# Causal attention: values for four heads at a time from rounded weight parts kept in DRAM, the mask inside VectorE's maximum, the first keys' output product from rounded parts

## The chip, the cores and the metric

One Trainium2 chip, one of its cores. The metric is the time of one launch in device microseconds, the median of three runs; a profiled execution gives the trace.

## The reference, cut to what matters

The input is 4 batches of 512 tokens of 256 numbers. Each batch goes through an attention over 256 memory rows (8 heads, three rounds, with entmax in place of softmax), and then through a block with causal self-attention and 16 experts. Only the causal self-attention and the preparation of its weights are touched here:

```python
h = rmsnorm(x, ln1_w)
q = (h @ wq).reshape(b, s, H, HD)      # H = 16 heads of HD = 128
k = (h @ wk).reshape(b, s, H, HD)
v = (h @ wv).reshape(b, s, H, HD)
scores = jnp.einsum('bqhd,bkhd->bhqk', q, k) / np.sqrt(HD)
scores = jnp.where(causal, scores, -1e9)
attn = jax.nn.softmax(scores, axis=-1)
ao = jnp.einsum('bhqk,bkhd->bqhd', attn, v).reshape(b, s, H * HD) @ wo
x = x + ao
```

All of it is fp32. A product in plain fp32 takes several passes of TensorE. Where an operand is split into a rounded part and what the rounding left (two tiles of type F32R), three products of rounded parts replace it, each in a single pass.

## The kernel before, in words

The program is a chain of stages. Setup makes constants and folds weights. The first memory attention (batch 0) follows, then the causal attention of batch 0. A loop over batches 1 to 3 holds a memory attention, with the experts of the batch before beside it, and a causal attention. The experts of the last batch end the program. Each engine has its own queue of instructions in an order written out by hand; semaphores join them. At each stage's end the engines meet.

**The first memory attention** has six turns (three rounds, two pairs of token tiles). In a turn VectorE makes a threshold tau four times (`update`, from `second_moment`, `newton` and `hermite`, L1238 to L1314), each from sums over what ScalarE and GpSimd made with the tau before (`sweep`, L844 and L1076). The chain of small VectorE instructions that makes tau works on 128x16 tiles. On GpSimd, `chunk` (L838) puts one unit of another job between the sweeps: `Split.part` (L604) takes a 256 KB piece of the experts' gate and up weights, rounds it (L609), and subtracts (L611) to get the rest. SP loads the pieces and stores both parts in DRAM as `wgu_split` (L594), with two buffers on each side. There are 25 pieces and 25 chunks. At a turn's end the last chunk of one turn and the first of the next follow each other without a sweep between; ahead of the last turn there are three in a row.

**The causal attention** (`causal_attention`, L1467) handles one batch with all 512 tokens at once, head by head. On TensorE a head h is (L1595): queries and keys, each 128x512 into banks 4 and 5 (L1548, three products of rounded parts for each half of the 256 inputs, for the first head plain fp32 from `first_w`); values into bank 4, tile by tile in plain fp32 (L1554); the transposes of the probabilities of head h - 1 (L1582); the scores of head h into banks 0 to 3, tile t with the keys up to its own, followed by a small bf16 product that adds the mask to the tile on the diagonal (L1565, L1567); the output product of head h - 1 into bank 5 (L1592). The keys product waits until ScalarE has saved bank 5 (`o_saved`, L1540).

ScalarE saves queries and keys (L1652) and two of the three banks of transposed probabilities (L1640, L1642), makes the exponentials and their row sums (L1658), and then saves the output product (L1646), in this order. VectorE saves the values (L1680) and one bank of transposed probabilities (L1704), takes the four maxima (L1685), the reciprocal of all four row sums (L1687), and splits the query and key weights of head h + 2 with two operations (L1696, L1699). GpSimd scales the probabilities (L1509) and subtracts for the lower part of the split weights (L1514). SP loads the weights of a head, 384 KB, when the values of the head two before are done (L1500). ScalarE's queue loads wo, 2 MB, at the stage's start (L1635). The residual of the block before is made on VectorE behind head 0 (L1712).

The heads 1 to 14 stand in loops of two heads each.

## Time and profile before

| | |
|---|---|
| median of 3 runs | 2115.86 us (2114.92 to 2116.83) |
| profiled execution | 2114.01 us, span 2112.2 us |
| TensorE (PE) busy | 1895.6 us, 90% |
| VectorE (DVE) busy | 1382.7 us, 65% |
| ScalarE (ACT) busy | 1038.3 us, 49% |
| GpSimd (POOL) busy | 694.8 us, 33% |
| mean granted TensorE clock | 0.963 |

PE is TensorE's products and PEld its weight loads, which run beside them. The clock is a share of 2.4 GHz; its other level is 1.2 GHz. The first causal attention starts at 301.6 us, the others at about 789, 1283 and 1778 us. A row of the timeline gives start and length in us; in brackets stands how long the engine was idle before it and what ended that. A row with a count over 1 is several instructions of one line run together.

### The profile page before, as it was taken

Reading aid. Unit: us, or ns where it says so; the run is one execution under the profiler, and the core shown is the slowest. Engines: PE = TensorE matmul, PEld = TensorE weight load, DVE = VectorE, ACT = ScalarE, POOL = GpSimd, SP = SyncE. Lnnn points to the kernel's source line nnn. Section 1 sums busy time; section 2 is a strip of 40 time slices with the busy share of each in tenths; the row PEclk is TensorE's granted clock in tenths of the full one; section 3 lists DMA queues with packets and bytes.
Section 4 is the critical chain, followed back from the end, with each engine's and each line's share of the span. In section 5 each row is a group of like instructions: output and inputs, shape, how many; then the busy total and the mean of one; then the engine's idle time right before and its main releaser. Section 6 shows DMA issues by size and latency. Waiting matters only on the chain. (4 is left out here: it accounts for less than half of the span.)

```text
span 2112.2 us, 33120 instructions
## 1 busy us (share of the span) xinstructions
PE 1895.6 (90%) x9338; PEld 1530.3 (72%) x9338; DVE 1382.7 (65%) x3763; ACT 1038.3 (49%) x2457; POOL 694.8 (33%) x1056
## 2 busy tenths in 40 slices
PE   7666589999899989998999988999899988999898
PEld 6555467778777777777777776777677776777787
DVE  5999964444999965443899984442799995444311
ACT  2766534542666544541576653553366653554211
POOL 0544514330443414430244432331133441333022
PEclk9877789999999999999999999999999999999999
DMA  4222221101222202101222212110132222110164
GB/s 135 75 94 72 100 65 38 39 21 53 89 100 93 95 21 77 37 30 48 72 95 88 90 44 80 37 38 7 58 120 88 88 81 67 38 42 15 58 218 156
DMA packets 75842, 151.22 MB, mean 72 GB/s; under 512 B 9328, under 2 KB 36720, under 8 KB 75696
## 3 DMA queue, kind: packets, MB, share of 16 engines
q1 hardware_dynamic: 64752, 139.03, 20.2%
q10 hardware_dynamic: 10944, 10.50, 1.6%
q8 instruction: 60, 0.98, 0.2%
q14 instruction: 86, 0.70, 0.1%
HBM read 134.16 MB, written 15.34 MB: 71 GB/s over the span
## 5 line engine op out<-in xcount | busy, mean ns | idle before, releaser
L547 PE MATMUL bank<-tT_hi,wgu 128*128 128x512 f32 x800 | 290.1, 422 | 19.8 <-ACT act_g L565 10.3
L1235 DVE BATCH_NORM_STATS2 bn_True<-r_True 128x6 f32<-128x512 f32 x432 | 269.1, 693 | 3.2 <-ACT r_True L1082 3.2
L850 POOL TENSOR_SCALAR r_True<-R_True,tau_True 128x256 f32<-128x256 f32 x432 | 197.0, 475 | 179.9 <-DVE tau_True L1262 179.9
L1509 POOL TENSOR_SCALAR prob_rest<-prob_rest,rinv_rest 128x128 f32<-128x128 f32 x192 | 136.5, 726 | 294.5 <-DVE rinv_rest L1687 294.5
L530 POOL TENSOR_TENSOR act_g<-act_g,cwB 128x512 f32<-128x512 f32 x88 | 112.1, 1274 | 345.8 <-ACT act_g L565 345.8
L1082 ACT ACTIVATE r_True<-R_True,neg_tau_True 128x256 f32<-128x256 f32 x432 | 179.4, 498 | 89.4 <-DVE tau_True L1262 89.4
L905 PE MATMUL bank<-fold_G,wT_True 128*128 128x256 f32 x768 | 176.1, 382 | 26.5 <-ACT R_True L1071 17.0
L547 PEld LDWEIGHTS bank<-tT_hi,wgu 128*128 128x128 f32 x800 | 153.1, 191 | 60.1 <-DVE hidden L573 12.9
L1071 ACT ACTIVATE R_True<-bank,one_less_max_True 128x256 f32<-128x256 f32 x288 | 111.8, 471 | 162.3 <-DVE one_less_max_True L1215 162.3
L557 PE MATMUL bank<-wd,hidden 128*128 128x256 f32 x800 | 190.1, 381 | 1.2 <-DVE hidden L573 1.2
L905 PEld LDWEIGHTS bank<-fold_G,wT_True 128*128 128x128 f32 x768 | 143.1, 190 | 52.4 <-ACT R_True L1071 22.2
L557 PEld LDWEIGHTS bank<-wd,hidden 128*128 128x128 f32 x800 | 152.6, 191 | 25.2 <-issue 1.6
L547 PE MATMUL bank<-tT_lo,wgu 128*128 128x512 f32 x400 | 159.9, 400 | 0.0
L565 ACT ACTIVATE act_g<-bank 128x512 f32<-128x512 f32 x100 | 59.4, 594 | 157.5 <-PE bank L547 157.5
L573 DVE TENSOR_TENSOR hidden<-act_g,bank 128x512 f32<-128x512 f32 x100 | 68.4, 684 | 96.6 <-POOL act_g L530 89.0
L1680 DVE COPY v_rest<-bank 128x512 f32<-128x512 f32 x48 | 33.2, 691 | 149.6 <-PE bank L1554 149.6
L1658 ACT ACTIVATE prob_rest<-bank,nmax_rest 128x128 f32<-128x128 f32 x192 | 101.0, 527 | 59.3 <-DVE nmax_rest L1685 54.3
L905 PE MATMUL bank<-fold_A,hT 128*128 128x256 f32 x512 | 118.6, 389 | 12.6 <-issue 9.2
L1565 PE MATMUL bank<-kT_rest,qT_rest 128*128 128x512 f32 (+3 forms) x384 | 127.5, 454 | 0.0
L1685 DVE TENSOR_REDUCE nmax_rest<-bank 128x1 f32<-128x128 f32 x192 | 93.1, 488 | 41.1 <-PE bank L1567 41.0
L905 PEld LDWEIGHTS bank<-fold_A,hT 128*128 128x128 f32 x512 | 99.0, 195 | 28.6 <-issue 10.5
L1592 PE MATMUL bank<-probT_rest,v_rest 128*128 128x128 f32 (+3 forms) x384 | 114.1, 440 | 2.0 <-DVE probT_rest L1704 2.0
(269 smaller groups left out, 3958.1 us busy)
## 6 DMA issues: line engine op xcount, KB each, us to landing
wgu<-wgu_split SPq DMA_DIRECT2D x100, 512.0 KB, 3.4
wqkv_rest<-in_wqkv SPq DMA_DIRECT2D x45, 384.0 KB, 3.1
wgu_split<-parts SPq DMA_DIRECT2D x25, 512.0 KB, 2.9
wd<-in_wd SPq DMA_DIRECT2D x100, 128.0 KB, 3.4
cwB<-cw_dram SPq DMA_DIRECT2D x32, 256.0 KB, 3.9
whole<-in_wgu SPq DMA_DIRECT2D x25, 256.0 KB, 3.3
wo_rest<-in_wo ACTq DMA_DIRECT2D x3, 2048.0 KB, 10.8
wqkv_first<-in_wqkv SPq DMA_DIRECT2D x15, 384.0 KB, 3.0
```

The costliest lines, as they stand in the source:

```text
L530: pool.tensor_tensor(self.act_g[:, n % 2, :], self.act_g[:, n % 2, :], self.cwB[:, n % BUFS, :], ALU.mult).then_inc(m.weighted_ready, 1)
L547: last = pe.matmul(self.ps[bank[which]][:, :], self.wgu[:, n % BUFS, w, which, c, :], t[:, c, :], start=(i == 0), stop=(i == len(terms) - 1))
L557: last = pe.matmul(self.ps[4 + t // 2][:, (t % 2) * D:(t % 2 + 1) * D], self.hidden[:, n % 2, t * P:(t + 1) * P], self.wd[:, n % BUFS, :], ...
L850: last = pool.tensor_scalar(r[:, i, j, e, :], R[:, pair[i], j, e, :], BIG, tau[:, i, 2 * j + e:2 * j + e + 1], ALU.min, ALU.max)
L905: last = pe.matmul(bank[:, at:at + MN], lhsT, rhs, start=(c == 0), stop=(c == NC - 1))
L1071: last = act.activation(R[:, t, u // 2, u % 2, :], ps[score_bank(s, t, u)][:, (u % 2) * MN:(u % 2 + 1) * MN], ACT.Relu, bias=one_less_max[ ...
L1082: last = act.activation(r[:, i, j, e, :], R[:, pair[i], j, e, :], ACT.Relu, bias=neg_tau[:, pair[i], 2 * j + e:2 * j + e + 1])
L1235: dve.bn_stats(bn[:, k % 2, i, j, :], r[:, i, j, :, :].rearrange("p e n -> p n e")).then_inc(m.stats_done, 1)
L1509: pool.tensor_scalar(prob[:, t, 0:w], prob[:, t, 0:w], rinv[:, t:t + 1], 1.0, ALU.mult, ALU.mult).then_inc(m.prob_ready, 1)
L1565: pe.matmul(ps[t][:, 0:(t + 1) * P], qT[:, t * P:(t + 1) * P], kT[:, 0:(t + 1) * P], start=True, stop=False)
L1592: last = pe.matmul(ps[5][:, j * P:S], v[:, e, j, :], probT[:, row, at:at + S - j * P], start=(j == 0), stop=(j == TB - 1))
L1658: act.activation(prob[:, t, 0:w], ps[t][:, 0:w], ACT.Exp, bias=nmax[:, t:t + 1], accum_out=rowsum[:, t:t + 1]).then_inc(m.exp_done, 1)
```

## The change

- The query and key weights of all heads and the value weights are split like the experts' weights, once, in the first memory attention, and kept in DRAM in one tensor `halves`: 16 units for queries and keys, 8 for values, 25 for the experts. `chunk` now holds two units. The weights of a head are loaded as two parts, 512 KB. The splitting operations in the causal attention go, and so do the experts' waits for the stored parts; the first head's weights are loaded when all is stored.
- Values are made for four heads at once: one product block is one tile of 128 tokens by the 512 columns of a group of four heads, six products of rounded parts. Head 0 makes all four blocks of its group, behind its scores; heads 1 to 12 make one block each. The weights of a group, 1 MB, have one buffer.
- Head 0 too uses rounded parts for queries and keys. The states' rounding and its rest are made in halves.
- The queries are saved with a negative scale, so the scores have the opposite sign. No mask product is issued. VectorE adds a mask (0, or 1e30 on what is forbidden) and takes the minimum in one instruction, which also writes the masked scores back to their bank. GpSimd builds the mask tile at the start of each causal attention.
- The first 128 keys' part of the output product uses rounded parts of values and of probabilities: three products. ScalarE rounds the probabilities as it saves them; VectorE subtracts for the rest. For a group's first tile of values, VectorE rounds and subtracts.
- The reciprocals are taken tile by tile, and GpSimd waits for each. wo is loaded by SP behind head 0. The loops over heads are written out. Setup no longer makes the mask and bf16 constants.

```diff
@@ -35,6 +35,8 @@
+GROUP = 4
+PART = DC * 2 * P
@@ -42,6 +44,10 @@
+V_FROM = H
+GU_FROM = V_FROM + H // GROUP * DC
+UNITS = GU_FROM + CH
+HALF_LOADS = H // 2
...
-def load_first(sp, m, io, b):
+def load_head(sp, m, h, dst):
+    sp.dma_start(dst[:, :, :, :, :].rearrange("p s w c n -> p (s w c n)").bitcast(F32), m.halves[h]).then_inc(m.w_in[h % 2], 16)
+def load_first(sp, m, b):
+    if not (isinstance(b, int) and b == 0):
+        sp.wait_ge(m.qk_done, b * (2 * H))
+        sp.nop(nofuse=True)
+    load_head(sp, m, 0, m.first_w)
...
@@ -585,21 +585,24 @@
     def sync(self, sp):
...
+        for n in range(UNITS + 2):
             if n >= 2:
                 sp.wait_ge(m.split_done, n - 1)
...
+                sp.dma_start(m.halves[n - 2], self.parts[:, n % 2, :, :].rearrange("p s n -> p (s n)").bitcast(F32)).then_inc(m.split_stored[n % 2], 16)
+            if n < UNITS:
+                sp.dma_start(self.whole[:, n % 2, :], self.io["units"][n]).then_inc(m.whole_in[n % 2], 16)
+        sp.wait_ge(m.split_stored[0], 16 * len(range(0, UNITS, 2)))
+        sp.wait_ge(m.split_stored[1], 16 * len(range(1, UNITS, 2)))
+        load_first(sp, m, 0)
...
@@ -838,8 +841,9 @@
             def chunk(n):
                 if beside and OWN <= n < CH:
                     experts.weigh(pool, n)
-                if not beside and 0 <= n < CH:
-                    split.part(pool, n)
+                if not beside:
+                    for unit in range(2 * n, min(2 * n + 2, UNITS)):
+                        split.part(pool, unit)
...
@@ -1469,91 +1473,100 @@
+        ident = consts[0]
+        mask = tile("mask", [P, S])
+        w_odd = tile("w_odd", [P, 2, 2, DC, HD], F32R)
+        w_head = (m.first_w, w_odd)
+        wv = tile("wv", [P, DC, 2, GROUP * HD], F32R)
+        v = tile("v", [P, 2, TB - 1, GROUP * HD])
+        v_first = tile("v_first", [P, 2, 2, GROUP * HD], F32R)
+        probT_first = tile("probT_first", [P, 2, S], F32R)
+        probT = tile("probT", [P, 2, S])
+        def v_made(h):
+            return 0 if h < 0 else min(TB + h, H)
+        VALUE_BANKS = (6, 7, 4, 6)
         T_GROUPS = ((6, (0,)), (7, (1, 3)), (3, (2,)))
...
+            def load_v(group):
+                at = V_FROM + group * DC
+                sp.dma_start(wv[:, :, :, :].rearrange("p c s n -> p c (s n)").bitcast(F32),
+                             m.halves[at:at + DC].rearrange("c p n -> p c n")).then_inc(m.wv_in, 16)
+            load_v(0)
+            load_head(sp, m, 1, w_odd)
+            for h in range(H - 2):
+                sp.wait_ge(m.qk_done, b * (2 * H) + 2 * (h + 1))
+                load_head(sp, m, h + 2, w_head[h % 2])
+                made = v_made(h)
+                if made % GROUP == 0 and made < H and made > v_made(h - 1):
+                    sp.wait_ge(m.v_done, b * H + made)
+                    load_v(made // GROUP)
+                if h == 0:
+                    sp.dma_start(wo[:, :, :], io["wo"].rearrange("(h p) d -> p h d", p=P)).then_inc(m.wo_in, 16)
...
             def scale(h):
...
                 for t in range(TB):
                     w = (t + 1) * P
+                    pool.wait_ge(m.rinv_ready, b * (H * TB) + (h * TB + t + 1))
+                    pool.nop(nofuse=True)
                     pool.tensor_scalar(prob[:, t, 0:w], prob[:, t, 0:w], rinv[:, t:t + 1], 1.0, ALU.mult, ALU.mult).then_inc(m.prob_ready, 1)
...
+            pool.memset(mask[:, :], 0.0).then_inc(m.mask_step, 1)
+            pool.wait_ge(m.mask_step, b * 2 + 1)
+            pool.nop(nofuse=True)
+            pool.affine_select(out=mask[:, S - P:S], in_=mask[:, S - P:S], compare_op=ALU.is_ge, fill=1e30,
+                               base=0, pattern=[[-1, P]], channel_multiplier=1).then_inc(m.mask_step, 1)
             pool.tensor_copy(m.x_last[:, :], x_all[:, place(b) * TB + (TB - 1), :]).then_inc(m.last_kept, 1)
...
+            for h in range(H):
+                scale(h)
         @block.tensor
...
+            def queries_keys(b, h):
+                pe.wait_ge(m.w_in[h % 2], b * (16 * HALF_LOADS) + 16 * (h // 2 + 1))
+                if h == 1:
+                    pe.wait_ge(m.v_saved, b * H + 3)
+                elif h > 1:
+                    pe.wait_ge(m.v_saved, b * H + v_made(h - 1))
+                w = w_head[h % 2]
                 for which in range(2):
                     if which == 1:
                         pe.wait_ge(m.o_saved, g + 1)
...
+                    terms = [(part, hT_hi, c) for c in range(DC) for part in range(2)] + [(0, hT_lo, c) for c in range(DC)]
+                    for k, (part, states, c) in enumerate(terms):
+                        if h == 0 and which == 0 and part == 0:
+                            pe.wait_ge(m.hT_hi_ready if states is hT_hi else m.hT_lo_ready, b * DC + (c + 1))
+                        last = pe.matmul(ps[4 + which][:, :], w[:, part, which, c, :], states[:, c, :], start=(k == 0), stop=(k == len(terms) - 1))
+                    last.then_inc(m.qk_done, 1)
+            def values(b, h, n, bank):
+                group, t = n // GROUP, n % GROUP
+                pe.wait_ge(m.wv_in, b * (16 * (H // GROUP)) + 16 * (group + 1))
+                if h > 0:
+                    pe.wait_ge(m.qk_saved, (b * H + h) * 2 + 1)
+                elif n == TB - 1:
+                    pe.wait_ge(m.v_saved, b * H + 1)
+                terms = [(states, part, c) for c in range(DC) for states, part in ((hT_hi, 0), (hT_hi, 1), (hT_lo, 0))]
+                for k, (states, part, c) in enumerate(terms):
+                    last = pe.matmul(ps[bank][:, :], states[:, c, t * P:(t + 1) * P], wv[:, c, part, :], start=(k == 0), stop=(k == len(terms) - 1))
+                last.then_inc(m.v_done, 1)
...
@@ -1562,16 +1575,18 @@
+                    pe.matmul(ps[t][:, 0:(t + 1) * P], qT[:, t * P:(t + 1) * P], kT[:, 0:(t + 1) * P], start=True, stop=True).then_inc(m.scores_done, 1)
             def transpose_prob(b, h):
                 g = b * H + h
                 pe.wait_ge(m.prob_ready, g * TB + TB)
+                if h == 0:
+                    pe.wait_ge(m.v_saved, b * H + TB)
                 for k, (bank, tiles) in enumerate(T_GROUPS):
                     if k == 0:
                         pe.wait_ge(m.pT_act_saved, g * 2 + 1)
+                        if not (isinstance(b, int) and h == 0):
+                            pe.wait_ge(m.pT_lo_saved, g)
...
@@ -1583,23 +1598,32 @@
+            def attend(b, h):
+                group, own = h // GROUP % 2, slice(h % GROUP * HD, (h % GROUP + 1) * HD)
+                pe.wait_ge(m.v_saved, b * H + (h // GROUP + 1) * GROUP)
                 pe.wait_ge(m.pT_act_saved, g * 2 + 3)
                 pe.wait_ge(m.pT_dve_saved, g + 2)
...
+                for k, (value, prob_part) in enumerate(((0, 0), (1, 0), (0, 1))):
+                    if prob_part == 1:
+                        pe.wait_ge(m.pT_lo_saved, g + 1)
+                    pe.matmul(ps[5][:, :], v_first[:, group, value, own], probT_first[:, prob_part, :], start=(k == 0), stop=False)
+                for j, (row, at) in enumerate(((0, 0), (1, 0), (0, 3 * P)), 1):
+                    last = pe.matmul(ps[5][:, j * P:S], v[:, group, j - 1, own], probT[:, row, at:at + S - j * P], start=False, stop=(j == TB - 1))
                 last.then_inc(m.o_done, 1)
...
+            def head(b, h):
+                queries_keys(b, h)
+                if h == 0:
+                    scores(b, h)
+                    for n, bank in enumerate(VALUE_BANKS):
+                        values(b, h, n, bank)
+                else:
+                    if v_made(h) > v_made(h - 1):
+                        values(b, h, v_made(h) - 1, 4)
                     transpose_prob(b, h - 1)
...
+                    scores(b, h)
+                    attend(b, h - 1)
...
+            for h in range(H):
+                head(b, h)
...
@@ -1632,39 +1652,37 @@
+                act.activation(probT_first[:, 0, :], ps[6][:, :], ACT.Copy).then_inc(m.pT_act_saved, 1)
                 act.wait_ge(m.pT_done, g * 3 + 3)
+                act.activation(probT[:, 1, 0:2 * P], ps[3][:, 0:2 * P], ACT.Copy).then_inc(m.pT_act_saved, 1)
...
+            def head(b, h):
+                for which, (dst, scale) in enumerate(((qT, -(HD ** -0.5)), (kT, 1.0))):
+                    act.wait_ge(m.qk_done, g * 2 + (which + 1))
                     act.activation(dst[:, :], ps[4 + which][:, :], ACT.Copy, scale=scale).then_inc(m.qk_saved, 1)
+                if h > 0:
                     save_prob(b, h - 1)
                 for t in range(TB):
                     w = (t + 1) * P
                     act.wait_ge(m.max_ready, g * TB + (t + 1))
...
+                    act.activation(prob[:, t, 0:w], ps[t][:, 0:w], ACT.Exp, bias=nmax[:, t:t + 1], scale=-1.0, accum_out=rowsum[:, t:t + 1]).then_inc(m.exp_done, 1)
+                if h > 0:
                     save_o(b, h - 1)
...
+            for c in range(DC):
+                act.activation(hT_hi[:, c, :], hT[:, c, :], ACT.Copy).then_inc(m.hT_hi_ready, 1)
+            for h in range(H):
+                head(b, h)
...
@@ -1674,34 +1692,44 @@
+            def save_v(n):
+                dve.wait_ge(m.v_done, b * H + (n + 1))
+                made, group, t = ps[VALUE_BANKS[n] if n < TB else 4], n // GROUP % 2, n % GROUP
+                if t == 0:
+                    dve.tensor_copy(v_first[:, group, 0, :], made[:, :]).then_inc(m.v_hi_ready, 1)
+                    dve.wait_ge(m.v_hi_ready, b * (H // GROUP) + (n // GROUP + 1))
+                    dve.tensor_tensor(v_first[:, group, 1, :], made[:, :], v_first[:, group, 0, :].bitcast(F32), ALU.subtract).then_inc(m.v_saved, 1)
+                else:
+                    dve.tensor_copy(v[:, group, t - 1, :], made[:, :]).then_inc(m.v_saved, 1)
+            def maximum(b, h, t):
+                dve.wait_ge(m.scores_done, (b * H + h) * TB + (t + 1))
+                dve.nop(nofuse=True)
+                dve.tensor_tensor_reduce(out=ps[t][:, 0:(t + 1) * P], in0=ps[t][:, 0:(t + 1) * P], in1=mask[:, S - (t + 1) * P:S],
+                                         scale=1.0, scalar=3e38, op0=ALU.add, op1=ALU.min, accum_out=nmax[:, t:t + 1]).then_inc(m.max_ready, 1)
+            def head(b, h):
                 g = b * H + h
...
+                if h > 0:
+                    if v_made(h) > v_made(h - 1):
+                        save_v(v_made(h) - 1)
                     save_prob(b, h - 1)
                 for t in range(TB):
...
+                    maximum(b, h, t)
+                if h == 0:
+                    save_v(0)
+                for t in range(TB):
+                    dve.wait_ge(m.exp_done, g * TB + (TB + t + 1))
+                    dve.reciprocal(rinv[:, t:t + 1], rowsum[:, t:t + 1]).then_inc(m.rinv_ready, 1)
+                if h == 0:
+                    for n in range(1, TB):
+                        save_v(n)
             def save_prob(b, h):
                 dve.wait_ge(m.pT_done, (b * H + h) * 3 + 2)
+                dve.tensor_copy(probT[:, 0, :], ps[7][:, :]).then_inc(m.pT_dve_saved, 1)
+                dve.wait_ge(m.pT_act_saved, (b * H + h) * 2 + 2)
+                dve.tensor_tensor(probT_first[:, 1, :], ps[6][:, :], probT_first[:, 0, :].bitcast(F32), ALU.subtract).then_inc(m.pT_lo_saved, 1)
```

## Rows read from the trace of the kernel before

**Rows 1.** The page's first line.

```profile
span 2112.2 us, 33120 instructions
```

**Rows 2.** Windows: stretch in us; busy us (instructions) per engine; PEclk; DMA share; GB/s.

```profile
75.00:306.00 231.00, 151.49 (x630) 122.92 (x631) 200.72 (x626) 138.85 (x326) 95.23 (x166) 0.78 0.23 78
301.60:311.50 9.90, 9.57 (x35) 5.52 (x36) 4.33 (x7) 3.26 (x8) 2.58 (x2) 0.80 0.89 277
332.84:343.23 10.39, 10.39 (x61) 8.01 (x59) 4.73 (x10) 5.25 (x13) 4.02 (x6) 1.00 0.11 38
```

**Rows 3.** Timeline, TensorE's weight loads in one head: start us, us, engine, line, operation.

```profile
332.84 0.30 PEld L1548 LDWEIGHTS bank<-hT_hi_first,w_hi_first 128*128 128x128 f32 x2
...
335.48 1.98 PEld L1554 LDWEIGHTS bank<-wqkv_first,hT 128*128 128x128 f32 x16
...
337.38 1.13 PEld L1582 LDWEIGHTS bank<-ident,prob_first 128*128 128x128 f32 x10
...
338.47 0.30 PEld L1565 LDWEIGHTS bank<-kT_first,qT_first 128*128 128x128 f32 x2
...
341.07 0.30 PEld L1592 LDWEIGHTS bank<-probT_first,v_first 128*128 128x128 f32 x2 [0.33 <-issue]
```

**Rows 4.** Timeline, VectorE and ScalarE in two heads of the first causal block.

```profile
319.07 1.07 DVE L1685 TENSOR_REDUCE nmax_first<-bank 128x1 f32<-128x128 f32 x3
...
338.56 0.69 DVE L1704 COPY probT_first<-bank 128x512 f32<-128x512 f32 x1 [0.18 <-PE bank L1582]
...
341.33 0.69 DVE L1685 TENSOR_REDUCE nmax_first<-bank 128x1 f32<-128x512 f32 x1 [0.41 <-PE bank L1567]
...
342.06 0.69 ACT L1658 ACTIVATE prob_first<-bank,nmax_first 128x512 f32<-128x512 f32 x1 [0.43 <-DVE nmax_first L1685]
...
343.63 0.60 ACT L1646 ACTIVATE oT_first<-bank 128x512 f32 x1 [0.80 <-PE bank L1592]
```

**Rows 5.** The page's costliest groups: line, out<-in, count | busy, mean ns | idle.

```profile
L573 DVE TENSOR_TENSOR hidden<-act_g,bank 128x512 f32<-128x512 f32 x100 | 68.4, 684 | 96.6 <-POOL act_g L530 89.0
```

**Rows 6.** The page's DMA issues: count, KB each, us to landing.

```profile
wgu<-wgu_split SPq DMA_DIRECT2D x100, 512.0 KB, 3.4
...
wo_rest<-in_wo ACTq DMA_DIRECT2D x3, 2048.0 KB, 10.8
```

**Rows 7.** Timeline, entry of the first causal block.

```profile
301.93 5.50 PE L1548 MATMUL bank<-hT,first_w 128*128 128x512 f32 x8 [0.96 <-PEq L792]
...
302.17 1.06 ACT L1664 ACTIVATE hT_hi_first<-hT 128x1024 fp32r<-128x1024 f32 x1 [0.80 <-PEq L792]
```

**Rows 8.** Windows right behind two pauses of TensorE of 3.2 us.

```profile
539.20:543.20 4.00, 3.85 (x16) 2.88 (x17) 4.00 (x7) 3.40 (x9) 1.39 (x4) 1.00 0.04 8
1032.70:1036.70 4.00, 3.98 (x11) 3.19 (x12) 4.00 (x7) 2.91 (x8) 1.39 (x4) 0.58 0.04 8
```

**Rows 9.** Timeline, GpSimd and VectorE near the last turns' boundary, first memory attention.

```profile
226.06 3.63 POOL L850 TENSOR_SCALAR r_False<-R_False,tau_False 128x256 f32<-128x256 f32 x8 [4.46 <-DVE tau_False L1262]
...
231.54 0.61 POOL L609 CAST parts<-whole 128x512 fp32r<-128x512 f32 x1
...
235.38 0.61 POOL L609 CAST parts<-whole 128x512 fp32r<-128x512 f32 x1 [1.89 <-DMA whole<-in_wgu]
...
235.38 0.63 DVE L1306 TENSOR_SCALAR z_m_False<-z_m_False 128x16 f32<-128x16 f32 x1
...
236.34 1.02 DVE L1310 SCALAR_TENSOR_TENSOR den_False<-z_m_False,num_False 128x16 f32<-128x16 f32 x1
```

**Rows 10.** Timeline, GpSimd and VectorE in an earlier turn of the same stage.

```profile
181.75 1.26 POOL L611 TENSOR_TENSOR parts<-whole,parts 128x512 fp32r<-128x512 f32 x1
...
184.19 0.17 DVE L1246 TENSOR_TENSOR bn_False<-bn_False,neg_tau_False 128x8 f32<-128x8 f32 x1
...
192.96 0.61 POOL L609 CAST parts<-whole 128x512 fp32r<-128x512 f32 x1
...
197.92 0.17 DVE L1262 TENSOR_SCALAR tau_False<-neg_tau_False 128x16 f32<-128x16 f32 x1
```

More of the change, by code:

```diff
@@ L1540, in qkv @@
                         pe.wait_ge(m.o_saved, g + 1)
-                    if whole:
-                        parts = ((first_w[:, which, :, :], hT),)
-                    else:
-                        w_high, w_rest = w_hi[:, e, which, :, :], w_lo[:, e, which, :, :]
-                        parts = ((w_high, hT_hi), (w_high, hT_lo), (w_rest, hT_hi))
-                    for k, (w_part, h_part) in enumerate(parts):
-                        for c in range(DC):
-                            last = pe.matmul(ps[4 + which][:, :], w_part[:, c, :], h_part[:, c, :],
-                                             start=(k == 0 and c == 0), stop=(k == len(parts) - 1 and c == DC - 1))
@@ L1550, in qkv @@
-                    last.then_inc(m.qkv_done, 1)
-                pe.wait_ge(m.qk_saved, g * 2 + 1)
-                for t in range(TB):
-                    for c in range(DC):
-                        last = pe.matmul(ps[4][:, t * HD:(t + 1) * HD], hT[:, c, t * P:(t + 1) * P], first_w[:, 2, c, :] if whole else wqkv[:, e, 2, c, :],
-                                         start=(c == 0), stop=(c == DC - 1))
-                last.then_inc(m.qkv_done, 1)
+                    terms = [(part, hT_hi, c) for c in range(DC) for part in range(2)] + [(0, hT_lo, c) for c in range(DC)]
```

168 lines of the change are left out of this document (32 added, 136 removed).

## The prediction

> **What bounds the kernel now.** I read the page first: the span is 2112.2 us [rows 1]; the profiled execution took 2114.01 us, so 1.8 us lie outside the span, and the median of the three runs is 2115.86 us. I work against 2114.0 and give every result with the 1.9 us between that and the median added. The windows by stage say who is busy: in the causal blocks TensorE is busy 10.39 of 10.39 us a head at full clock while VectorE has 4.7 us and GpSimd 4.0 [rows 2]. In the first memory attention it is the other way round: from 75 to 306 us VectorE is busy 200.7 of 231 us, TensorE 151.5, at a granted clock of 0.78 [rows 2]. So whatever leaves TensorE in the causal blocks counts in full until another chain ends later; what is laid on GpSimd in the first memory attention counts where VectorE has to wait for it. The three later memory attentions and the last experts do not change in what they issue.
>
> **One head on TensorE, before.** The weight loads that open each part of a head give its price, to the next head's first load at 343.23: queries and keys 335.48 - 332.84 = 2.64 us (12 single-pass products of 512 columns, 0.22 each), values 1.90, transposes 1.09, scores with masks 2.60, output product 343.23 - 341.07 = 2.16; sum 10.39 [rows 2, 3].
>
> **One head on TensorE, after.**
> - Values: eight fp32 products of 128 columns (1.90) go; one block of six rounded-part products of 512 columns comes, 16 blocks for 16 heads: 6 x 0.22 = 1.32. Gain 0.58.
> - Masks: four bf16 products go. The output product moves the same 1280 fp32 columns without masks in 2.16 against 2.60: gain 0.44.
> - Output product of the first keys: 512 of 1280 fp32 columns cost 2.16 x 0.4 = 0.86; three rounded products cost 0.66: gain 0.20.
> New head: 2.64 + 1.32 + 1.09 + 2.16 + 1.96 = 9.17 us, gain 1.22. Times 16 heads and 4 blocks: -78 us, if TensorE stays the bound.
>
> **What is late next in a steady head.** I count from the first transpose, X. Before, VectorE copied its transposed part at X+1.18 (338.56 - 337.38), the last maximum ran from X+3.95 to X+4.64, the last exponential started at X+4.68, and the save of the output product's bank took 0.60 us [rows 3, 4]. That save is what the next keys product waits for. After: copy X+1.18 to 1.87, the new subtraction of the rounded probabilities to about X+2.5, then four masked maxima. Three plain maxima in a row, of 128, 256 and 384 columns, took 1.07 us, and the fourth, 0.69 by itself, adds some 0.6 behind them [rows 4]: 1.67. The new form, one operand in PSUM and one in SBUF, has a neighbour of the same price: the 128x512 product of a bank and act_g takes 684 ns [rows 5] against 0.69 us for the maximum [rows 4]. Its accumulator output is not in the trace; per maximum I bound it by 0 and by 0.3 us and take 0.15, near the 0.17 us of the smallest VectorE instructions [rows 10]. The last maximum then ends at 2.5 + 1.67 + 0.6 = X+4.8; exponential and accumulator read +0.75; save +0.6; with two hand-overs about X+6.6. TensorE gets there at 1.09 + 2.16 + 1.96 + 1.32 = X+6.53. The wait is then 0 with a free accumulator and about 0.75 us with 0.3 us each; with starts and hand-overs never exactly in step I take 0.15 in 60 heads: +9 (0 to +45).
>
> The Trainium skill (VectorE: DVE Perf Modes, Two Vector instructions with no wait between them) says that an op which also writes out its accumulator is two instructions, the main one and an accumulator read. No row here has such a VectorE op, so the trace neither agrees nor speaks against it. By that rule the free accumulator, the lower end, drops out, and the sum stays as it is.
>
> VectorE's own load is no bound: of 10.39 us it is busy 4.7, and it loses two 512-column operations a head and gains one, the accumulators and three reciprocals of the smallest size. GpSimd loses its subtraction and keeps the scaling; each reciprocal comes by itself, so scaling starts behind the last maximum, at about X+5.1, and takes the head's 4.0 us [rows 2] less one subtraction of 1.26 [rows 10], 2.8. Transposes are queued behind the value block (V heads) and have over 1 us to spare; in heads 13 to 15, with no value block, TensorE arrives at about X+7.9 and the scaling and its hand-over end about X+8.2: +0.3 in three heads. In heads 1, 5 and 9 the first row block of a group needs a second VectorE operation, 0.7 us ahead of all the above: +0.3 to 0.5 each. The longer tail of the last head (its output product waits for the extra subtraction) is +0.3. Sum of these small ones: +2.2 a block.
>
> **Entry of a causal block.** Before, the fp32 queries and keys start at once, at 301.93, and take 5.50 us, at half clock first [rows 7]; the stretch's mean clock is 0.80 [rows 2]. After, they have to wait for the rounding of half of the states (1.06/2 us from 302.17 [rows 7]) and then for the lower parts from VectorE; twelve single passes at 0.43 (half clock) start near 302.8 and end near 307.5; then the scores wait for the keys' save, which before was hidden under the values. Net +1.3 us a block (0 to +2.5). The mask is built on GpSimd in that time and not waited for.
>
> **The value weights' load.** A group's 1 MB goes into one buffer. Its load for group 1 can be issued only when block 3 of group 0 is done, at the end of head 0, and block 4 is wanted right after the queries and keys of head 1, 2.64 us later. 512 KB land in 3.4 us, 2048 KB in 10.8 [rows 6]: between them 1 MB is 5.0 to 5.9 us, with the issue 5.4. The stall is 2.8 us (2.2 to 3.6). Groups 2 and 3 have a whole head in between and are hidden; the 2 MB load of wo is now behind this load on the SP queue and ahead of head 3's weights, which have 20 us. After a pause of 3.2 us TensorE ran 4 us at a mean clock of 0.58 in one place and at 1.00 in another [rows 8]; a fall to 0.58 for 4 us costs 1.7 us, half of that 0.8. So +3.6 a block (2.2 to 5.3).
>
> **Edits that I cost at nothing.** The head loops become straight code: a head takes 10.39 us inside a loop now, with TensorE busy throughout [rows 2], so there is no loop cost to win and the same number of waits. The loads per head grow from 384 KB to 512 KB and a quarter of 1 MB, under a DMA share of 0.11 [rows 2], and are issued a head ahead. The negative scales of queries and exponentials ride in instructions that are there. The experts' waits for the split weights fall away at a place where they had long been met, and the first head's weights are asked for at the end of the splitting, some 25 us before use. The constants that setup no longer makes were made while GpSimd had nothing else.
>
> Causal blocks together: -78 + 9 + 4 x (2.2 + 1.3 + 3.6) = -78 + 9 + 28 = -41 us.
>
> **The first memory attention.** GpSimd now splits 49 units instead of 25, two in each chunk. A unit is 0.61 + 1.26 us [rows 9, 10]. By time alone it would fit: GpSimd waits 4.46 us for tau behind one unit [rows 9]. But rows 9 show what a unit does to VectorE: at 235.38, when a cast started on GpSimd, VectorE's 16-column step took 0.63 us instead of 0.17 and ended with the cast, and the next but one, under the subtraction, took 1.02 us. That one unit under the chain that makes tau cost 0.46 + 0.84 = 1.3 us. Everything waits for tau. So I lay the added units over the chains:
> - Third evaluation of a turn: first unit ends 183.01 (181.75 + 1.26), the second would run to 184.9, and the chain starts at 184.19 [rows 10]: held about 0.6, in 5 turns: +3.
> - Between turns two chunks follow each other, now four units. The third needs the store and load behind the first: 3.84 us in the one place seen (231.54 to 235.38 [rows 9]). First unit done 192.96, third from 196.8 to 198.7, fourth to 200.7; the chain ends at 197.92 now [rows 10]. Held by each of four GpSimd instructions in turn it ends near 200.8: +2.8, at 4 boundaries: +11.
> - The last boundary has six units. Past the first pair, two buffers of 3.84 + 1.87 us give one unit each 2.9 us, so the last ends about when the next sweep is due, and chains on both sides are held: +3.5. The last turn's own second and third evaluation: +2.
> Sum +19 us (0 if VectorE slips between GpSimd's instructions and the units' cover is the idle time only; +28 if the transfers, doubled in number, come later and hold the finals as well).
>
> The Trainium skill (GPSIMD Engine Reference, Key points) has GpSimd share its SBUF interfaces with VectorE, with contention for instructions in a two-port mode or with two SBUF inputs. The trace agrees: the two rows of 0.63 and 1.02 us. It speaks against this half of the change and, in the causal blocks, for it: the masked maximum has one input in PSUM, and the two-input splits beside the scaling are gone.
>
> **Sum.** 2114.0 - 41 + 19 = 2092 for a profiled execution, 2094 us in terms of the median.
>
> **Rivals.**
> 1. The splitting is as good as hidden. For it: GpSimd's idle 4.46 us per evaluation. Against it: rows 9. Then +3 instead of +19: 2078.
> 2. The masked maximum is dearer. For it: four of them now start behind an added subtraction, and they are the chain's longest part. At 0.2 us each the wait is 0.35 us in 60 heads: +21 instead of +9, 2106.
> 3. Slower than before: the same chain takes over as the bound of every head. Place: the keys product, waiting for the output bank's save behind the exponentials. Price: each 0.1 us by which the four maxima and the subtraction are longer than I take is 0.1 us in 60 heads, 6 us. It decides when the wait passes 0.5 us (22 us of gain left, divided by 60 heads, on top of 0.15), an accumulator of 0.24 us, or a masked maximum that reads and writes its bank at less than the rate of [rows 5]; at 0.5 us each the wait is 1.55 us, +93 instead of +9: 2178. Against it: the neighbour's 684 ns.
> 4. The gain is the full one: no wait at the keys product, a quick load, little holding: -78 + 18 + 6 = -54: 2062.
>
> **Chances.** Forecast 0.45, rival 1 0.2, rival 2 0.17, rival 3 0.1, rival 4 0.08. The range for 8 in 10 is 2066 to 2118: below it lie half of rival 4 and little else, above it rival 3. A change within 0.2% is within 4.2 us, about what a measurement of this kernel can tell. Faster takes the forecast, rivals 1 and 4 and most of rival 2: 0.84; the same, where rivals 2 and 3 meet, 0.06; slower, the rest of rival 3, 0.10.
>
> **What would show it.** A head with a value block in 9.2 to 9.4 us; above 9.8 the chain of maxima is the bound, and the keys product's wait names ScalarE's save of oT. The wait at the value product of head 1 near 2.8 us, four times, put down to the DMA. In the first memory attention VectorE's 16-column steps of 0.6 and 1.3 us beside GpSimd's, and the causal block starting near 320 instead of 301.6; a start at 305 is rival 1. Masked maxima with starts more than 0.3 us further apart than the plain ones would make the prediction wrong on the slow side, single-pass value products above 0.22 us too.

## The result and the profile after

The changed kernel takes 2086.03 us (median of four runs, 2078.45 to 2088.49) against 2115.64 for the one before: ratio 0.985 [0.983, 0.988]. The profiled execution took 2085.12 us; its page begins, beside [rows 1]:

```profile
span 2083.3 us, 31489 instructions
```

The stages of the two profiled executions, each taken from its first GpSimd instruction, say where the 28.9 us went (M: memory attention, C: causal attention of a batch):

| us | start of C1 | C1 | M2 | C2 | M3 | C3 | M4 | C4 | last experts |
|---|---|---|---|---|---|---|---|---|---|
| before | 301.7 | 206.3 | 281.4 | 211.0 | 283.0 | 210.8 | 283.9 | 206.9 | 127.2 |
| after | 318.8 | 192.0 | 281.4 | 198.9 | 284.3 | 200.2 | 284.4 | 196.8 | 126.6 |

The first memory attention gave 17.1 us back, the four causal attentions won 47.2. Windows of the kernel after, with the columns of [rows 2]; the second is a head with a value block, the last two are the 6 us behind the waits for value weights in C1 and C3:

```profile
75.00:318.77 243.77, 141.88 (x627) 116.88 (x625) 217.41 (x629) 140.66 (x332) 137.36 (x213) 0.78 0.41 140
353.57:362.93 9.36, 9.36 (x48) 7.34 (x47) 4.20 (x15) 5.13 (x13) 2.09 (x5) 1.00 0.16 56
337.57:343.57 6.00, 6.00 (x29) 4.59 (x30) 4.26 (x13) 2.37 (x8) 0.00 (x0) 1.00 1.09 360
1296.36:1302.36 6.00, 6.00 (x21) 5.20 (x22) 2.71 (x5) 0.98 (x2) 0.00 (x0) 0.52 1.02 341
```

A head takes 9.36 us instead of 10.39 [rows 2], with TensorE busy throughout. Its weight loads in the timeline after, the counterparts of [rows 3], and two loads behind waits:

```profile
353.57 0.76 PEld L1556 LDWEIGHTS bank<-hT_hi_first,w_odd_first 128*128 128x128 f32 x4
...
356.20 0.41 PEld L1568 LDWEIGHTS bank<-wv_first,hT_hi_first 128*128 128x128 f32 x2
...
357.56 1.25 PEld L1597 LDWEIGHTS bank<-ident,prob_first 128*128 128x128 f32 x10
358.77 1.60 PEld L1578 LDWEIGHTS bank<-kT_first,qT_first 128*128 128x128 f32 x8
...
362.93 0.19 PEld L1556 LDWEIGHTS bank<-hT_hi_first,first_w 128*128 128x128 f32 x1
...
382.91 0.88 PEld L1556 LDWEIGHTS bank<-hT_hi_first,first_w 128*128 128x128 f32 x4
...
1296.36 0.50 PEld L1568 LDWEIGHTS bank<-wv_rest,hT_hi_rest 128*128 128x128 f32 x2 [3.67 <-issue]
```

Queries and keys 2.63 us, values 1.36, transposes 1.21, scores and output product 4.16. The last row is the wait for group 1's value weights in C3; the view of waits puts it down to the DMA, 2.3 us in C1 and 3.3 in each other block (it counts from the end of TensorE's products; from load to load it is 2.7 and 3.7).

VectorE and ScalarE in the head at a group boundary, where the chain is longest (timeline, as [rows 4]):

```profile
378.64 0.68 DVE L1732 TENSOR_TENSOR probT_first_first<-bank,probT_first_first 128x512 fp32r<-128x512 f32 x1
379.24 0.29 DVE L1708 CUSTOM_DVE_ANT_0 bank<-bank,mask_first 128x128 f32<-128x128 f32 x1
...
379.45 0.47 DVE L1708 CUSTOM_DVE_ANT_0 bank<-bank,mask_first 128x256 f32<-128x256 f32 x1
379.83 0.14 DVE L1708 DVE_READ_ACCUMULATOR2_ANT nmax_first<- 128x1 f32 x1
379.83 0.60 DVE L1708 CUSTOM_DVE_ANT_0 bank<-bank,mask_first 128x384 f32<-128x384 f32 x1
380.34 0.14 DVE L1708 DVE_READ_ACCUMULATOR2_ANT nmax_first<- 128x1 f32 x1
380.34 0.73 DVE L1708 CUSTOM_DVE_ANT_0 bank<-bank,mask_first 128x512 f32<-128x512 f32 x1
380.99 0.14 DVE L1708 DVE_READ_ACCUMULATOR2_ANT nmax_first<- 128x1 f32 x1
...
381.17 0.69 ACT L1676 ACTIVATE prob_first<-bank,nmax_first 128x512 f32<-128x512 f32 x1
...
381.95 0.60 ACT L1664 ACTIVATE oT_first<-bank 128x512 f32<-128x512 f32 x1
```

An accumulator read starts with the next maximum: four masked maxima take 379.24 to 381.13, 1.89 us. The oT save ends at 382.55 and the keys product's load comes at 382.91, with no wait even here.

In the first memory attention VectorE's busy time from 75 us on grew from 199.7 us (200.7 up to 306 us [rows 2]) to 217.4. Of these 17.7 us, 2.8 are four more statistics instructions (L1239), which fall behind 75 us because the stage runs 3 us late there; the rest is steps that take longer. One chain at a boundary of turns, the group of the chain's first step, by line (mean 170 ns before), and two other places where VectorE is held, in a third evaluation and behind a chain:

```profile
125.81 0.61 POOL L612 CAST parts<-whole 128x512 fp32r<-128x512 f32 x1 [1.84 <-DMA whole<-in_units]
126.50 1.26 POOL L614 TENSOR_TENSOR parts<-whole,parts 128x512 fp32r<-128x512 f32 x1
```

```profile
125.86 0.59 DVE L1302 SCALAR_TENSOR_TENSOR u_m_False<-u_m_False,z_m_False 128x16 f32<-128x16 f32 x1
...
126.57 1.23 DVE L1308 TENSOR_TENSOR z_m_False<-w_m_False,u_m_False 128x16 f32<-128x16 f32 x1
```

```profile
L1250 DVE TENSOR_TENSOR bn_False<-bn_False,neg_tau_False 128x8 f32<-128x8 f32 x16 | 5.0, 310 | 1.2
```

```profile
154.28 1.26 POOL L614 TENSOR_TENSOR parts<-whole,parts 128x512 fp32r<-128x512 f32 x1
154.84 0.73 DVE L1250 TENSOR_TENSOR bn_False<-bn_False,neg_tau_False 128x8 f32<-128x8 f32 x1
...
170.41 2.59 DVE L1334 TENSOR_SCALAR R_False<-R_False,neg_tau_False 128x256 f32<-128x256 f32 x4
...
171.31 1.28 POOL L614 TENSOR_TENSOR parts<-whole,parts 128x512 fp32r<-128x512 f32 x1
```

VectorE's step of 0.17 us ends with GpSimd's instruction, as in [rows 9], and the four 128x256 steps of L1334 take 2.59 us where they took 1.14 before. From 75 us to the stage's end 17 single 128x16 steps are longer than 0.4 us (reciprocals left out), 12.0 us more than their 0.17 each; before there are 2, with 1.3 us.

Not all of the 17.1 us is held steps. The first threshold tau is made at 54.15 us instead of 52.34, and no held step lies ahead of it; all of the delay is there at 36.6 us. TensorE's clock had fallen between 30 and 36 us, where it was full before (windows, before and after):

```profile
30.00:36.00 6.00, 4.92 (x23) 4.39 (x24) 1.55 (x3) 0.46 (x2) 0.00 (x0) 1.00 0.84 272
30.00:36.00 6.00, 4.80 (x15) 3.93 (x16) 0.69 (x1) 0.36 (x1) 0.61 (x1) 0.72 0.70 222
```

These 1.8 us go at least in part with the clock, for which 6 x (1 - 0.72) gives 1.7, and are not a fixed price of the change: in the ten kernels below the first tau is 0.3 to 0.4 us later than before where the clock held in these 6 us, and 0.7 to 1.3 us where it fell to 0.72.

### The profile page after: what moved, and what is told of

Its sections match the earlier page's. It is cut to its first block and busy times, and to the rows that moved or that the text cites. A ratio compares the mean times of both kernels' runs of the same rounds, so it can differ in the third digit from the quotient of the medians.

```text
span 2083.3 us, 31489 instructions
## 1 busy us (share of the span) xinstructions
PE 1831.8 (88%) x8522; PEld 1495.0 (72%) x8522; DVE 1373.3 (66%) x4175; ACT 1032.5 (50%) x2461; POOL 620.2 (30%) x1048
## 5 line engine op out<-in xcount | busy, mean ns | idle before, releaser
L1239 DVE BATCH_NORM_STATS2 bn_True<-r_True 128x6 f32<-128x512 f32 x432 | 268.9, 692 | 3.2 <-ACT r_True L1086 3.2
L1528 POOL TENSOR_SCALAR prob_rest<-prob_rest,rinv_rest 128x128 f32<-128x128 f32 x192 | 100.2, 541 | 369.3 <-DVE rinv_rest L1723 369.3
L1578 PE MATMUL bank<-kT_rest,qT_rest 128*128 128x512 f32 (+3 forms) x384 | 113.4, 439 | 2.3 <-ACT kT_rest L1670 2.3
L1213 DVE TENSOR_REDUCE mx_True<-bank 128x2 f32<-128x512 f32 x144 | 97.2, 685 | 21.9 <-PE bank L909 21.5
L932 PE MATMUL bank<-ident,R_False 128*128 128x128 f32 x192 | 36.2, 350 | 81.2 <-DVE R_False L1334 65.7
L1096 ACT ACTIVATE R_True<-R_True,neg_tau_True 128x256 f32<-128x256 f32 x204 | 84.9, 500 | 39.5 <-DVE tau_True L1266 39.5
```

Source lines behind the costliest of these rows:

```text
L1213: dve.tensor_reduce(mx[:, t, 2 * j:2 * j + 2], ps[score_bank(s, t, 2 * j)][:, :].rearrange("p (u n) -> p u n", u=2), op=ALU.max, axis=AX.X ...
L1239: dve.bn_stats(bn[:, k % 2, i, j, :], r[:, i, j, :, :].rearrange("p e n -> p n e")).then_inc(m.stats_done, 1)
L1528: pool.tensor_scalar(prob[:, t, 0:w], prob[:, t, 0:w], rinv[:, t:t + 1], 1.0, ALU.mult, ALU.mult).then_inc(m.prob_ready, 1)
L1578: pe.matmul(ps[t][:, 0:(t + 1) * P], qT[:, t * P:(t + 1) * P], kT[:, 0:(t + 1) * P], start=True, stop=True).then_inc(m.scores_done, 1)
```

## Experiments

All start from the changed kernel. Starts and stage times are read as in the table.

**Experts' units moved.** In the chunks one unit each (the 24 for queries, keys, values); the experts' 25 in C1, two behind each head's scaling, with their loads and stores on SP:

```diff
-                if not beside:
-                    for unit in range(2 * n, min(2 * n + 2, UNITS)):
-                        split.part(pool, unit)
+                if not beside and 0 <= n < GU_FROM:
+                    split.part(pool, n)
...
             for h in range(H):
                 scale(h)
+                if isinstance(b, int) and b == 0:
+                    for n in late_units(h):
+                        late_part(pool, m, n)
...
```

> From the changed kernel: the 24 units of query, key and value weights stay in the first memory attention, one to a chunk; the 25 units of the experts' weights are rounded in the first causal attention, two behind each head's scaling on GpSimd, with tT, tT_hi and tT_lo as buffers. Theory (the second unit of a chunk delays VectorE's threshold chain, and nothing in the causal attention waits for GpSimd): the causal attention starts near 301.7 us instead of 318.8, the block keeps its 192 us (within 2), so 17 us in all, about 2069. Rival A (the 17 us came from something else in the preparation, such as the stage's clock or the doubled DMA traffic on its own): the start moves by less than 8 us. Rival B (rounding beside the scaling holds VectorE in the heads as it did in the chain): the period of a head with units rises above 9.36 us by 0.5 us or more, 6 us and more in all.

Measured: 2065.39 us, ratio to before 0.977 [0.974, 0.980]. C1 starts at 299.7, 19 us earlier. VectorE's busy time in the stage is back at 199 us:

```profile
75.00:299.73 224.73, 143.19 (x624) 118.25 (x624) 199.15 (x624) 137.92 (x325) 93.36 (x163) 0.79 0.21 74
```

Of the 19 us, 1.4 are the start of the stage, where the first tau comes at 52.70 instead of 54.15. C1 takes 195.8 us, 3.8 more; 1.7 of that is a fall of the clock to 0.72 for 6 us. Rival A's number falls, but not yet its second half: this edit takes the units' loads and stores out of the stage together with the rounding. The kernels with the rounding left out separate the two. Rival B falls: from head 2 on a head with units takes 9.35 to 9.78 us in C1. The median is 3.6 us below the theory's 2069. Part of that is luck: in the profiled execution C2 to C4, which the edit doesn't touch, are 8.0 us shorter than after, as the clock did not fall behind their waits.

**Values one head later.**

```diff
         def v_made(h):
-            return 0 if h < 0 else min(TB + h, H)
+            return 0 if h < 0 else min(TB + max(h - 1, 0), H)
```

> From the changed kernel, one edit: each group's value blocks are made one head later (blocks 4 to 7 in heads 2 to 5, and so on), so that the load of group 1's value weights has a whole head more. Theory (the wait of head 1 and the half clock that follows it in blocks 2 to 4 are the price of that load): no wait at a value block in head 2, 2.5 us less in block 1 and about 6 us less in each of the others (3.3 us of wait and some 2.7 us lost at half clock until 1302 us), 20 us in all, 2066. Rival A (the clock falls for another reason, such as the entry's work): only the waits go, 2.5 + 3 x 3.3 = 12 us. Rival B (the wait moves: head 1 without a value block now waits for the scaled probabilities of head 0): under 6 us.

Measured: 2065.37 us, 0.975 [0.974, 0.977]. The wait is gone and none takes its place; the blocks take 189.6, 192.6, 193.6 and 190.1 us, 21.9 less than after: 2.4 in C1, 6.3, 6.6 and 6.7 in the others (the medians differ by 20.7). Against that execution the price of the load was 22 us, not the waits' 12 alone; both rivals fall.

**Both.**

> The two edits above together. If they are independent, the gains add: 17 + 20 = 37 us from the changed kernel, 2049. If the load traffic of the experts' units disturbs the weights of the heads in block 1, less than 33.

Measured: 2056.24 us, 0.971 [0.970, 0.973]: 29.8 us less than after, not 37. C2 to C4 take 194.0, 193.8 and 190.0, but C1 199.9. GpSimd there (timeline):

```profile
312.25 2.06 POOL L1551 TENSOR_SCALAR prob_first<-prob_first,rinv_first 128x128 f32<-128x128 f32 x4 [10.71 <-DVE rinv_first L1749]
326.37 0.61 POOL L1478 CAST tT_hi<-tT 128x512 fp32r<-128x512 f32 x1 [12.06 <-DMA tT<-in_units]
```

Behind head 0's scaling GpSimd waited 12 us for the first late unit, whose load stood behind the 2 MB of wo; head 1's probabilities lay behind it, and TensorE waited 5.6 us for them (waits, L1623). A mistake in my edit.

**wo later.** `if h == 0:` ahead of wo's load becomes `if h == 5:`.

> From the changed kernel, one edit: the 2 MB load of wo is issued in head 5 instead of right behind the value weights of group 1. Theory (wo shares the DMA engines with the value weights): the wait in head 1 shrinks from 2.3 us (block 1) and 3.3 us (blocks 2 to 4) to 1.3 to 2.3 us, and the half clock behind it may go. Rival (1 MB takes its 5.8 us by itself): the waits stay within 0.3 us.

Measured: one run, 2074.35 us. The waits stay: 2.1, 3.1, 3.2 and 3.1 us, 0.1 to 0.2 less. The rival holds. Yet C2 to C4 are 2.4 to 3.3 us shorter, 9.0 in all, since the clock did not fall. So the price of the load, as the shift measures it, is 13 us when the clock holds and 22 when it falls in three blocks. The 6 us behind the wait in C3, to be held against 1296.36 above:

```profile
1291.85:1297.85 6.00, 6.00 (x29) 4.59 (x30) 4.29 (x13) 2.39 (x8) 0.00 (x0) 1.00 0.01 4
```

That wo's place decides this is not shown: with wo where it was, the kernel with the experts' units moved also kept its clock in C2 to C4 and lost it in C1.

**Rounding left out in part.** First every second unit, then all but the first two:

```diff
-        pool.tensor_copy(self.parts[:, n % 2, 0, :], self.whole[:, n % 2, :]).then_inc(m.rounded, 1)
+        w = PART if n % 2 == 0 or n < 2 else 1
+        pool.tensor_copy(self.parts[:, n % 2, 0, 0:w], self.whole[:, n % 2, 0:w]).then_inc(m.rounded, 1)
...
```

In the second kernel w is `PART if n < 2 else 1`; the subtraction is cut to w columns in the same way. Both leave out the rounding of most of the weights, so they compute something else.

> From the changed kernel: every second unit's cast and subtraction on GpSimd shrink to one column (those weights are then not rounded parts at all, the output is another), while all 49 loads and stores stay. Theory (GpSimd's work beside the threshold chain costs, the transfers don't): the causal attention starts near 301 us, as with 24 whole units. Rival (the transfers and the waits for them set it): it starts above 310.

> From the changed kernel: the casts and subtractions of all units but the first two shrink to one column (the output is another), all loads and stores stay. Theory (a unit costs where it lies over a chain, and with one unit to a chunk only the pairs at the turns' ends and a few others do): the first 25 units cost less than the second 25 did, 5 to 10 us, so the causal attention starts at 290 to 296. Rival A (every unit costs alike): 283 or so. Rival B (only second units cost): 299 and above.

Measured, one execution of each: C1 starts at 304.9 and at 296.2. Leaving out every second unit takes 13.8 us off, 4 short of the theory's 301 and well below the rival's 310; leaving out the rest takes off 8.8 more, and the start lies at the upper edge of the theory's 290 to 296, between rivals A and B. VectorE's busy time follows:

```profile
75.00:304.93 229.93, 139.30 (x624) 115.57 (x624) 204.98 (x626) 138.55 (x327) 103.50 (x210) 0.81 0.42 148
```

```profile
75.00:296.16 221.16, 131.55 (x624) 109.98 (x624) 196.36 (x625) 137.98 (x326) 70.06 (x208) 0.84 0.44 154
```

With every second unit 8 steps are above 0.4 us (6.1 us in excess), with nearly none no step is; with 24 whole units alone it is 1 (1.0 us). So the transfers don't slow VectorE: with all 49 of them and nearly no rounding it is busy 196.4 us, less than the 199.7 before. With the 26 whole units of the first kernel C1 still starts 3.3 us later than before with its 25, and 1.2 of that stands at the first tau. For the rest, that the transfers shift the whole units over other chains is a reading and not shown.

**Two more maxima a head.**

```diff
+                    if t == TB - 1:
...
+                        for k in range(2):
+                            dve.tensor_tensor_reduce(out=m.tT[:, k, :], in0=ps[t][:, :], in1=mask[:, :], ..., accum_out=spare[:, k:k + 1])
                     maximum(b, h, t)
```

> From the changed kernel: in every head two more masked maxima of the last tile (128x512, output into tT, result unused) stand ahead of the real one, 1.3 us more on VectorE. Theory (TensorE bounds the head, and the chain of maxima, exponentials and oT save has 0.6 us to spare before the keys product, 0.4 us more inside it): a head grows from 9.36 us by 0.3 to 0.6 us, 20 to 35 us in all, and the keys product now waits for ScalarE's save of oT. Rival A (the chain binds already): 1.3 us a head, about 80 us. Rival B (there is more room than I read): no change.

Measured: one run, 2108.24 us; a head takes 9.76 us, 0.40 more for 1.22 us of added work (from the first added maximum's start to the real one's), and the keys product waits for the oT save (windows, timeline):

```profile
364.96:374.72 9.76, 9.66 (x48) 7.26 (x47) 5.43 (x20) 5.01 (x13) 2.09 (x4) 1.00 0.48 162
```

```profile
366.72 0.77 PEld L1557 LDWEIGHTS bank<-hT_hi_first,first_w 128*128 128x128 f32 x4 [0.53 <-ACT oT_first L1665]
```

The theory holds: the chain has 1.22 - 0.40 = 0.8 us to spare in the changed kernel. In heads 2, 6 and 10 of C1, each right behind a head that makes a group's first block, the period is 10.02 or 10.03 us, so less is to spare there, under 0.6 us.

**The mask alone undone.**

```diff
-                dve.tensor_tensor_reduce(..., in1=mask[...], op0=ALU.add, op1=ALU.min, accum_out=nmax[:, t:t + 1])
+                dve.tensor_reduce(nmax[:, t:t + 1], ps[t][:, 0:(t + 1) * P], op=ALU.min, axis=AX.X)
...
+                    pe.matmul(ps[t][:, t * P:(t + 1) * P], ident_bf[:, :], mask_bf[:, :], start=False, stop=True)
```

> From the changed kernel, the mask alone undone: the bf16 product adds it to the diagonal tile again, and VectorE takes a plain minimum of the negated scores. Theory (TensorE bounds the head, so the masks' 0.44 us count in full and the cheaper maxima don't): the head grows from 9.36 to 9.80 us, 60 to 64 heads, 26 to 28 us in all, 2113. Rival (the masked maxima with their accumulator reads cost something on the path): the head grows by less than 0.35 us.

Measured: 2107.37 us, 0.997 [0.995, 0.998]; a head takes 9.80 us:

```profile
363.05:372.85 9.80, 9.80 (x52) 7.50 (x51) 4.12 (x12) 5.14 (x13) 2.08 (x5) 1.00 0.48 161
```

The theory holds: 0.44 us, and the cheaper maxima give nothing back. The medians differ by 21 us, not 26 to 28: in this profiled execution the clock fell behind one wait, after in three.

**The first keys' product alone undone.**

```diff
...
-                    pe.matmul(ps[5][:, :], v_first[:, group, value, own], probT_first[:, prob_part, :], start=(k == 0), stop=False)
+                pe.matmul(ps[5][:, :], v[:, group, 0, own], probT_first[:, :], start=True, stop=False)
...
```

> From the changed kernel, the first keys' output product alone undone: one fp32 product of 512 columns again, with no rounded parts of the probabilities and of the first row block's values, and none of VectorE's subtractions for them. Theory: the head grows by 0.86 - 0.66 = 0.20 us, 13 us in all. Rival A (VectorE's added subtraction costs on the path): it grows by less than 0.1 us or shrinks. Rival B (an fp32 product of 512 columns costs its full 4 passes, 0.88, and the three parts less than 0.66): more than 0.25.

Measured: 2090.65 us, 0.988 [0.986, 0.990]; a head takes 9.52 us:

```profile
363.96:373.48 9.52, 9.52 (x47) 7.15 (x46) 3.82 (x15) 5.25 (x13) 2.08 (x5) 1.00 0.46 162
```

0.16 us, between my 0.20 and rival A's bound of 0.1. Over the heads that is some 10 us; the medians differ by 4.6, and the profiled execution after had lost some 7 us to the clock, this one 1.7 (below).

**The repaired combination.** Late units from head 1 on, wo in head 11, values one head later. Against the kernel with both edits:

```diff
-    return range(GU_FROM + 2 * h, min(GU_FROM + 2 * h + 2, UNITS)) if h >= 0 else range(0)
+    return range(GU_FROM + 2 * (h - 1), min(GU_FROM + 2 * h, UNITS)) if h >= 1 else range(0)
```

> The late experts' units and the shifted values together, with two repairs: the late units start behind head 1 instead of head 0, and wo is loaded in head 11. In the first try GpSimd waited for the first late unit's load, queued behind the 2 MB of wo, and head 1's transposes waited 5.6 us for the scaling behind it. Theory: block 1 falls from 199.9 to about 190, the other blocks stay near 193: 10 us less than 2056.2, so 2046. Rival (rounding beside the scaling holds VectorE and TensorE throughout block 1): block 1 stays above 194.

Measured: 2050.84 us, 0.969 [0.968, 0.971], the fastest here. C1 takes 194.5 us, so the sum is 5 us short of the theory's, and it is above the rival's 194. But the rival's reason, rounding that holds VectorE throughout, is not what the trace shows: with two late units most heads keep 9.36 us. GpSimd's units lie in VectorE's idle time, but for the end of the second subtraction, beside which a copy from a bank takes its usual 0.69 us (timelines):

```profile
344.18 0.61 POOL L1478 CAST tT_hi<-tT 128x512 fp32r<-128x512 f32 x1
...
346.80 1.27 POOL L1480 TENSOR_TENSOR tT_lo<-tT,tT_hi 128x512 fp32r<-128x512 f32 x1
```

```profile
342.68 0.16 DVE L1753 RECIPROCAL rinv_first<-rowsum_first 128x1 f32<-128x1 f32 x1 [0.71 <-ACT prob_first L1706]
347.08 0.69 DVE L1733 COPY v_first<-bank 128x512 f32<-128x512 f32 x1 [4.23 <-PE bank L1598]
```

Four heads take 0.8 to 1.2 us longer, 4.0 us in all (10.19, 10.55 and 10.45 instead of 9.36, and 8.89 instead of 8.00), and head 0, at a lower clock, 0.9. Waits in C1 are 1.4 us for value weights and 1.5 us for scaled probabilities. That the units' traffic is behind both is likely and not tested.

## Why the prediction was right, point by point

The forecast of 2094 was 8 us above the median, in its range, and of the right sign. That it came so near is partly luck: 23 us of costs that did not come stand against 12 us of dearer heads and 7.5 of a dearer load.

- **Head on TensorE** (predicted 9.17 and a wait of 0.15): 9.36 and no wait. Three parts are dearer than their terms: values 1.36 for 1.32, transposes 1.21 for 1.09, scores and output product 4.16 for 4.12. The masks' 0.44 was measured as 0.44, the first keys' 0.20 as 0.16. That the transposes are 0.12 us longer stays unexplained.
- **Wait at the keys product** (+9): nothing. The margin I put at zero is 0.8 us. The four maxima take 1.89 us where I had 2.27: the accumulator read of 0.14 us runs beside the next maximum and is paid only behind the last. The Trainium skill (VectorE: DVE Perf Modes, Two Vector instructions with no wait between them) calls such an op two instructions; the trace agrees, 0.14 us each, nearly all hidden.
- **Small ones** (+2.2 a block): heads 13 and 14 take 8.00 us, 9.36 less 1.36, without a wait, and the boundary head above starts its keys on time.
- **Entry of a block** (+1.3 a block): with the values shifted the four blocks are 16.7, 18.4, 17.3 and 16.8 us shorter than before. 16 heads at 1.03 make 16.5, so entry, tail and small ones together cost nothing.
- **The value weights' load** (+3.6 a block, 14.4): the term that was most too small, measured as 22 us by the shift. The wait of 2.8 us was right for C1 (2.7 between the loads) and 0.9 short in C2 to C4 (3.7), where the 1 MB landed 5.8 to 5.9 us after its issue began instead of 4.9; why it is slower there is open. The clock I had charged 0.8 us a block; it fell in three of the four. By 6 x (1 - granted clock), with 0.72, 0.52 and 0.51, that is 1.7 + 2.9 + 2.9 = 7.5 us. With a clock that holds, as in the kernel with wo later, the load costs 13 us, and 14.4 was right.
- **Causal blocks**: -41 predicted, -47.2 measured. Without the load, -55 against -69: three costs that did not come (wait, small ones, entry: 23 us in all) against 12 us of dearer heads; some 3 us are left over.
- **First memory attention** (+19): +17.1, and +14.9 to +18.0 in the six kernels that round 49 units there. The mechanism was right, and its own share is 15.6 us behind the first tau (14.5 to 17.5 in the six), as the first 1.8 stand ahead of any held step. How late each tau of the stage is against the kernel before gives the terms. Third evaluations: 0.5 to 0.6 us in each of the five turns, 2.7 where I had 3; there the chain's first step, 128x8, is held, as at 154.84 above. The first turn's second evaluation adds 0.6 that I did not have. Boundaries: 2.7, 2.7, 2.6 and 1.0 where I had 2.8 each; at the third, half of it is the 128x256 steps at 170.41, which I had not counted as part of the chain. The last boundary: 1.3 for 3.5. The last turn: 2.0 for 2. The Trainium skill (GPSIMD Engine Reference, Key points) names the SBUF interfaces that GpSimd and VectorE share; the trace agrees: the held steps end with GpSimd's instruction.

Rival 1 (hidden splitting) falls by the start at 318.8, rivals 2 and 3 by the 0.8 us to spare. Rival 4 was right that no head waits at the keys product, and wrong in the head's price, the load and the memory attention.

## What to carry to other kernels

Work for an idle engine is not free beside another engine's chain of tiny instructions: place it where the neighbour waits. 25 units moved from the chains to behind the heads' scaling took 17 to 19 us off the one stage and put 4 to 5 on the other (10 where the first unit's load came late). Before a load into a single buffer is accepted, look for the consumer that can come one step later; one changed line was worth 13 us, and 22 with the clock. And price a pause of TensorE with the clock behind it.

## What the runs showed of the hardware

- **The clock behind a pause.** Eight of these kernels kept the wait for value weights, which makes 32 pauses of 2.5 to 3.9 us between one of TensorE's weight loads and the next. Behind 12 of them the granted clock averaged 0.50 to 0.75 over the next 6 us, part or all of them at the lower level, 1.2 GHz; behind 20 it stayed at 1.00, 2.4 GHz. The same code pausing at the same place did either: in C3 3.7 us was followed by 0.52 in one kernel and 3.8 us by 1.00 in another. So a pause of some 3 us cost 0 to 3 us more, and executions of the changed kernel lie up to 10 us apart.
- **Masked maxima.** One of 128x512 over a bank and an SBUF mask takes 0.73 us, the plain one 0.69 [rows 4]; undoing them changed nothing but TensorE's share.
- **VectorE beside GpSimd.** In the first memory attention after, 36 small VectorE steps (`tensor_scalar`, `tensor_tensor`, `scalar_tensor_tensor` on 128x4 to 128x16) start while a GpSimd cast or subtraction of 128x512 has more than 0.2 us to run. 34 of them end with it, 0.02 to 0.04 us later; the other two, which start at the same moment as GpSimd's instruction, take their usual 0.17 us. Not every form is held: 42 statistics instructions of 128x512 take their usual 0.68 to 0.71 us beside the same units, and 13 reductions of 128x512 theirs of 0.66 to 0.69.
